# First passes in pairs from the eleventh chunk, a context load issued earlier, and strip sums five passes later

### What does this kernel compute?

```python
k = (ctx @ wk.T) ; v = (ctx @ wv.T)            # 2 x 4096 keys, 16 heads of 16
scores = einsum('nhqd,nhkd->nhqk', q, k) / SCALE
scores = where(mask, scores, -inf)
attn = softmax(scores)                          # needs the maximum of each row
out = einsum('nhqk,nhkd->nhqd', attn, v) @ wo.T
x = x + out
```

### What was edited?

The table `BESIDE` of first passes beside each chunk begins with chunk 10 instead of chunk 9 (two passes, then four in each of the five chunks behind it; the sum stays 22). TensorE makes them in pairs, one pair between the two key projections and one between the two value projections, where it made them one by one between the four projections and behind the last. VectorE's order is the same as before, for up to four passes. The load of chunk 11 is issued at chunk 8, ahead of the loads of the second half of the keys, instead of at chunk 9. The first two strip sums begin at passes 179 and 220 instead of 174 and 218, and the products behind them at steps 182 and 223 instead of 177 and 221.

```diff
--- before.py
+++ after.py
@@ -59,7 +59,7 @@
 HALVES = 5
 CHUNKS = B * NC
 LAST_ODD = 11
-BESIDE = {9: 1, 10: 3, 11: 3, 12: 3, 13: 4, 14: 4, 15: 4}
+BESIDE = {10: 2, 11: 4, 12: 4, 13: 4, 14: 4, 15: 4}
 EARLY = sum(BESIDE.values())
 HALF_STEPS = PAIR_STEPS // 2
 HALF_KEYS = S // 2
@@ -71,10 +71,10 @@
 FOLDED = PAIRS - HALF_PAIRS
 STORE_AT = {2 * pair + 6: pair for pair in range(FOLDED)}
 GATHER_AT = {21: (0, 1), 22: (2, 3), 27: (4, 5, 6, 7), 31: (8, 9, 10, 11)}
-SUMS_AT = (174, 218)
+SUMS_AT = (179, 220)
 SUM_PARTS = 6
 SUM_GAP = 5
-SCALES_AT = (177, 221, 244)
+SCALES_AT = (182, 223, 244)
 BIG = 3.0e38
 EPS = 1e-5
 
@@ -420,7 +420,7 @@
                         sp.wait_ge(k_out[j][e], 16 * NC // 2)
 
             for c in range(CHUNKS):
-                if c + 2 < CHUNKS and c != NC:
+                if c + 2 < CHUNKS and c not in (NC, NC + 1):
                     load_context(c + 2)
                 store_k(c)
                 if c == 3:
@@ -434,6 +434,7 @@
                     batch_stored()
                     load_keys(0)
                 if c == NC:
+                    load_context(NC + 3)
                     load_keys(1)
                 if c == LAST_ODD + 1:
                     for e in range(2):
@@ -944,7 +945,7 @@
                 for a in beside[1:2]:
                     maximum(a)
                 low_k(c, 1)
-                for a in beside[2:]:
+                for a in beside[2:4]:
                     maximum(a)
                 if c < NC:
                     read_masks(c)
@@ -1271,17 +1272,13 @@
                 beside = list(early_steps(c))
                 pe.wait_ge(ctx_split, c + 1)
                 project_k(c, 0)
-                for a in beside[0:1]:
+                for a in beside[0:2]:
                     early_max(a)
                 project_k(c, 1)
-                for a in beside[1:2]:
-                    early_max(a)
                 project_v(c, 0)
-                for a in beside[2:3]:
+                for a in beside[2:4]:
                     early_max(a)
                 project_v(c, 1)
-                for a in beside[3:]:
-                    early_max(a)
                 if c == 1:
                     turn_x()
                 if c == 2:
```

### Where does the old version spend its time?

The page is one execution under the profiler, slowest core; times in us unless marked ns, Lnnn a source line. Parts: engine busy times, 40 slices in busy tenths (PEclk is TensorE's granted clock), DMA queues, the critical chain, the costliest instruction groups (busy, mean ns, idle before and its releaser), DMA issues.

```text
span 693.9 us, 14281 instructions
## 1 busy us (share of the span) xinstructions
PE 663.4 (96%) x5638; PEld 433.1 (62%) x5638; DVE 454.8 (66%) x801; ACT 430.6 (62%) x772; POOL 434.1 (63%) x250
## 2 busy tenths in 40 slices
PE   5998899999999999999969999999997799999998
PEld 4897676645555555555535555555553688888888
DVE  5444456768888888888868989898112545444444
ACT  4656243458877887888757788777853435444431
POOL 5446245458889888988867898888854034444420
PEclk9999999869999999999989999999998889999999
DMA  8798957724555645464893599331102021223000
GB/s 324 252 316 268 287 199 197 137 46 86 74 92 85 99 82 85 76 110 71 122 216 71 85 155 135 58 69 39 61 1 92 0 92 61 92 94 102 15 1 30
DMA packets 35118, 77.67 MB, mean 112 GB/s; under 512 B 7153, under 2 KB 17906, under 8 KB 30834
## 3 DMA queue, kind: packets, MB, share of 16 engines
q1 hardware_dynamic: 35058, 76.85, 48.2%
HBM read 55.32 MB, written 21.50 MB: 111 GB/s over the span
## 4 chain that ended last, share of the span: by engine, by line
PE 85%; issue 5%; DMA 3%; SPq 2%; POOL 2%; DVE 1%; ACT 1%; POOLq 0%; ACTq 0%
PE ps_v L1250 20%; PE ring L1233 16%; PE ps_a L1193 10%; PE ring L1220 6%; PE ring L1130 5%; PE ring L1131 5%; PE ring L1132 5%; PE ps_a L1130 3%; PE ps_a L1131 3%; PE ps_a L1132 3%; PE ps_v L1130 2%; PE ps_v L1132 2%; PE ps_v L1131 2%; DMA ctx_raw<-ctx_in 2%; DMA V<-o_rows 1%
## 5 line engine op out<-in xcount | busy, mean ns | idle before, releaser
L924 DVE CUSTOM_DVE_ANT_0 xnT<-ps_a,mask_bias 128x1024 bf16<-128x1024 f32 x256 | 310.7, 1222 | 71.0 <-PE ps_a L1193 68.6
L592 POOL TENSOR_TENSOR probs_main<-probs_main,mask_int 128x1024 int32<-128x1024 int32 x110 | 259.5, 2377 | 52.4 <-ACT probs_main L733 51.6
L733 ACT ACTIVATE probs_main<-ring 128x512 f32<-128x512 f32 x440 | 237.6, 596 | 71.4 <-PE ring L1233 60.9
L1193 PE MATMUL ps_a<-kst_late,qst 50*128 50x512 f32 x400 | 151.4, 459 | 5.5 <-DVE unit_max L924 5.5
L1233 PE MATMUL ring<-qst,kst_late 50*128 50x256 f32 x800 | 150.1, 307 | 0.0
L1233 PEld LDWEIGHTS ring<-qst,kst_late 50*128 50x128 f32 x800 | 108.4, 187 | 62.6 <-ACT probs_main L733 28.7
L1250 PE MATMUL ps_v<-probs_main,V 128*17 128x256 f32 x1760 | 140.3, 392 | 1.1 <-POOL probs_main L592 1.1
L1193 PEld LDWEIGHTS ps_a<-kst_late,qst 50*128 50x128 f32 x400 | 61.8, 191 | 9.6 <-DVE unit_max L924 7.8
L537 POOL TENSOR_TENSOR ctx_low<-ctx_raw,ctx_high 128x1024 fp32r<-128x1024 f32 x14 | 33.8, 2415 | 51.1 <-ACT ctx_high L665 51.0
L1220 PE MATMUL ring<-mask_turned,ident_bf 64*64 64x512 bf16 x512 | 54.5, 406 | 0.3
L640 POOL TENSOR_TENSOR down_low<-V,down_high 128x1024 fp32r<-128x1024 f32 x8 | 19.1, 2394 | 56.8 <-ACT down_high L786 56.8
(11 more groups left out here) (201 smaller groups left out, 1101.1 us busy)
## 6 DMA issues: line engine op xcount, KB each, us to landing
kst_late<-k_parts SPq DMA_DIRECT2D x150, 128.0 KB, 4.7
k_parts<-kp_main SPq DMA_DIRECT2D x20, 512.0 KB, 4.0
ctx_raw<-ctx_in SPq DMA_DIRECT2D x16, 512.0 KB, 5.6
V<-up_w SPq DMA_DIRECT2D x8, 1024.0 KB, 4.8
k_parts<-kp_odd SPq DMA_DIRECT2D x12, 512.0 KB, 3.9
kst_first<-k_parts SPq DMA_DIRECT2D x42, 128.0 KB, 4.3
V<-down_w SPq DMA_DIRECT2D x8, 512.0 KB, 3.9
o_rows<-w_q SPq DMA_DIRECT2D x12, 256.0 KB, 2.3
```

What stands on the lines that cost most here:

```text
L592: pool.tensor_tensor(tile.bitcast(I32), tile.bitcast(I32), keep, ALU.mult).then_inc(pool_masked, 1)
L733: act.activation(probs(g)[:, c * 512:(c + 1) * 512], ring[:, TURN["scores", g, c] % RING, :], ACT.Exp).then_inc(ring_done, 1)
L924: dve.tensor_tensor_reduce(unused[:, a % 2 * 1024:(a % 2 + 1) * 1024], ps_a[:, a % 2, :], mask_bias[:, t, keys * 1024:(keys + 1) * 1024], ...
L1193: ins = pe.matmul(ps_a[:, a % 2, c * 512:(c + 1) * 512], qst[base:base + ROWS, slot, t * P:(t + 1) * P], kst(half)[base:base + ROWS, at:at ...
```

### How long did it take before?

| | |
|---|---|
| time, median of 3 runs | 694.68 us (690.47 to 705.39) |
| the profiled execution | 695.64 us, span 693.9 us |
| TensorE matmul busy | 663.4 us (96%) |
| VectorE, ScalarE, GpSimd busy | 454.8, 430.6, 434.1 us |
| chain that ended last, TensorE's share | 85% |
| mean granted TensorE clock | 0.968 |

### What happened to the run time?

Faster: a run takes 2.8% less time than it did.

| | before | after |
|---|---|---|
| time, median (range), 4 runs each | 695.89 us (690.47 to 705.39) | 680.75 us (672.09 to 685.16) |
| ratio | | 0.9722, 95% interval 0.9667 to 0.9778 |
| the profiled execution, its span | 695.64 us, 693.9 us | 683.08 us, 681.3 us |
| mean granted TensorE clock of the profiled execution | 0.968 | 0.965 |

What follows compares the result with a forecast made beforehand. TensorE was taken to set the pace, so its standstills count: 3.2 + 1.5 + 0.5 + 0.85 x 7.5 = 11.6 us, of which the next limit takes back 1. Predicted 683.5 us, between 677 and 692.

Steps and rivals of the forecast that it cites:

- the strips' sum: At pass 174, VectorE's 6.01 us wait for gathered rows: moving the sum saves 5.5 us idle, about 2 for clock, counted 85%.
- pairing saves a few switches between projections and score products, at most 1 us: TensorE's early first passes among the context chunks: pairing them saves a few switches, at most 1 us, summed as 0.5.
- the wait for the first keys: TensorE's idle 3.24 us ahead of the first pass in chunk 9: starting one chunk later takes it away.
- slow products: Behind the chunk 9 gap, products start 0.42 us apart instead of 0.23; the later start takes away about 1.5 us.
- the next limit: The split of the following chunk and exponentials, expected to take back 1 us of the 11.6 us gain.
- The second wait that the prediction feared: At pass 220: a later first product delays the second gather, so VectorE waits as long as at 174, 6 us.
- The case that the prediction named for a loss: VectorE waits at pass 220, first wait only halves, early gap gone: about 697 us; slower by over 2% has chance 0.03.
- the clock at the start of the attention: The phase of half clock around 135 to 150 us, left as it is, with no term in the sum.

### Why was the prediction right in its direction and too small?

The forecast was 683.5 us, 677 to 692, most likely a gain of under 2%. Measured were 0.9722 of the time before (0.9667 to 0.9778), about 675.4 us: a gain of 19.3 us where 11 were forecast.

**Main cause.** Two stages became shorter: the projections of chunks 9 to 15 with the first passes among them, up to TensorE's first product behind the chunks, from 63.01 to 51.44 us (11.6 us), and the attention passes 172 to 180 from 19.39 to 11.75 us (7.6 us). In the first stage the pairing of the passes does most. With the passes one by one again and all else as changed the stage took 60.02 us, so pairing is worth 8.6 us and the later start with the earlier load the other 3.0. (The stage scatters: with the sums alone put back, and so with the same early code, it took 54.31 us, TensorE idling 2.48 us instead of 0.83 for the context of chunk 11, with a stretch of the lower clock behind it. The price of pairing does not hang on that: a chunk with four passes took 9.06 us one by one and 7.47 us in pairs, 8.7 us for 22 passes.) In the second the later place of the strips' sum alone does it: with the sums put back at passes 174 and 218 the eight passes took 19.29 us again.

**The step that failed: "pairing saves a few switches between projections and score products, at most 1 us".** It was counted as 0.5 us, and it was 8.6. I took pairing for a change of order that leaves every pass its own time. It was two things, of the same size:

- The two passes of a pair belong to two heads, whose keys and queries lie on rows 0 to 63 and 64 to 127 of the array, 50 rows each. The four products of such a pair took 0.67 us to the next start (0.78 between value projections), and one pass of two products alone took 0.66: the second pass was nearly free. With both passes of a pair put on the same 64 rows, the four took 1.12 us, and the stage 55.73 instead of 51.44 us: 4.3 us. The operands "50x512" in the timeline of the kernel before and the base row in the code, `GROUP_ROWS * side` with `side = a % 2`, were there to be read.
- 11 blocks of score products stand between projections instead of 22. With as many blocks as pairs, but without the gain of the two halves, the stage was 55.73 us, and with 22 blocks 60.02: 4.3 us, or 0.39 us for each change away and back that is saved. The waits of the weight loader in this stage show the changes as idle time for which the profile names no releaser ("issue"), in the kernel before (waiter and releaser: us in total, times, longest us)

```profile
PEld ring L1130 <- issue: 5.5, 15, 0.4
...
PEld ps_v L1130 <- issue: 2.2, 6, 0.4
```

and in the kernel after

```profile
PEld ring L1131 <- issue: 2.2, 6, 0.4
...
PEld ps_v L1131 <- issue: 1.8, 5, 0.4
```

that is, 21 such waits at the return to the projections became 11.

The Trainium skill, page "TensorEngine Tiling (Array Packing)", section "Theoretical Speedup", gives a speedup of up to 2x where a small dimension, here the rows of the contraction, is at most 64. The trace agrees in kind: 1.12 us against 0.67 or 0.78 us for a block of four, a factor of 1.7 or 1.4 with the block's start included. The same page of the Trainium skill, section "Key Properties", says that changing the tiling mode drains TensorE. The 0.39 us for each change saved fit that, but no run here shows whether it is a drain or something else.

**Right: the wait for the first keys.** The idle 3.24 us ahead of the first pass had no releaser in the trace, and I took it for the wait for the first keys, with slow products behind it, 4.7 us together less 1 us for the next limit. Late start and early load together brought 63.01 - 60.02 = 3.0 us, with the scatter just told. With the first pair put back to chunk 9 a gap of 3.10 us stood there again. The landings of the loads show that it is the keys: in the kernel before, the last of their six loads was issued at 66.73 us and landed 4.60 us later, at 71.33, and the pass began at 71.42; the queries, which the pass awaits too, had landed by 49.30 us. The slow products were a lower clock, granted at 0.50 from 73 to 75 us; in the kernel after it stayed at 1.00 through the stage. The next limit was there as well: the arrival of the context of chunk 11. TensorE idled 0.83 us ahead of that chunk, and 4.82 us with its load issued late again. The later start and the earlier load therefore need each other: one takes a gap of 3 us away from chunk 9, and the other keeps most of it from coming back at chunk 11.

**Right, and undersized: the strips' sum.** VectorE's wait of 6.01 us at pass 174 and TensorE's 5.5 us behind it, with a stretch of lower clock, were counted as 7.5 us, of which I kept 85%, since the data would land only 1 us before the new place. So 6.4 us were counted, and the whole 7.6 came. The slack was as thin as forecast: in the kernel after, the last gathered rows landed at 353.97 us and the sum began at 354.58, 0.6 us later (0.4 to 2.3 us in the four other runs with the sum at pass 179), and a little less would have brought a part of the wait back. The second wait that the prediction feared, at the second sum's new place (pass 220) because its gather waits for the first product, did not appear: its rows landed at 409.79 us, and the sum began at 413.64.

**Two sums that do not come out.** The prediction's terms, 11.6 us less 1, give 684.1 us and not 683.5. The case that the prediction named for a loss, a second wait for gathered rows at pass 220, was priced at about 697 us; with its own terms (4.2 us off for the early stage, 3.8 off for half of the first wait, 7.5 on for the second) it comes to about 694.2. Neither changes which step failed.

**Left out: the clock at the start of the attention.** I took the stretch of half clock as fixed. It is not: passes 22 to 44 took between 33.4 and 42.2 us in the seven traces of this case, before, after and with parts put back. This scatter is as large as one term of the sum, and in the profiled execution of the changed kernel it hid 6 us of the gain.

### What carries over to other kernels?

Before a reordering is priced as a matter of switches, see which rows of the array the neighbouring products use: two passes of 50-row products on different halves, issued back to back, cost here little more than one (0.67 or 0.78 us against 0.66), while a single pass between full-size products paid for itself and for the change on either side. Where a gap at one place is removed, look which arrival comes next (here a context load that was issued 4 us later in the same queue) and move that too. Where a clock phase scatters by several microseconds, compare lengths of stages at equal milestones rather than spans.

### What did the runs show of the hardware that was not expected?

- The second of two score passes was nearly free: 0.67 us between key projections and 0.78 us between value projections for four products on two halves of the rows, 0.66 us for two on one half, 1.12 us for four on one half. Why the two places differ by 0.11 us no run shows. The four were issued as two on the lower half and then two on the upper, not alternately.
- The granted clock fell to the lower level (0.50, 1.2 GHz) in all seven traces where the attention begins, with TensorE busy for 9.54 us (before) and 9.88 us (after) of the 10 us in which it fell; how long it stayed low differed between executions (passes 22 to 44: 33.4 to 42.2 us), without a cause that these runs show.
- Behind a single idle gap of 3.24 us TensorE's products of the same shape started 0.42 us instead of 0.23 us apart for about 3 us, and the granted clock was at its lower level (0.50 from 73 to 75 us, 1.00 from 76 us on). It was also 0.50 behind the gaps of 2.48, 3.10 and 4.82 us of the other runs. Behind the gaps of 0.83, 1.17 and 1.59 us it stayed at 1.00; behind that of 0.83 us the products started 0.34 and then 0.23 us apart.
